# Edge records of eight, the run search on ScalarE, gathers held to VectorE's slots, and a LayerNorm tail with its centering done ahead

### Which function is being tuned?

```python
msg = x[src] + edge_attr_64                      # (400000, 64)
agg = segment_sum(msg, dst, num_segments=12500)  # dst is sorted
h = relu(agg @ W1 + b1)                          # (12500, 128)
y = x + (h @ W2 + b2)                            # (12500, 64)
out = (y - mean(y)) / sqrt(var(y) + 1e-5)        # over the 64 features
```

### What does the change do?

FINE goes from 16 to 8, so a record has half as many edges and a pass twice as many records; the searched range has twice as many entries. The search is a `Sign` activation on ScalarE with a summed output, which is twice the number found less the length of the range, so the fetch addresses the records in halves. VectorE only turns the sum into an address (`locate`); the search comes two slots earlier, and the fetch is issued one slot earlier than before. GpSimd's gathers of slot s wait until VectorE has made s slots. The weights are loaded after the last search, into its buffers. In the tail, W2's rows are centered once, and x (with b2) is centered for each block ahead of its use, so that `center` is one addition; for the blocks from the tenth on (five of 14) the final product is on VectorE. The order of the tail's instructions on ScalarE and VectorE changes: `square`, `relu` of the block after next, `root`; and `center`, `variance`, `invert`, `center_x` of four blocks on.

```diff
...
@@ -12,7 +12,7 @@
 TOP = 256
 CROWS = 88
 SLOT = 12
-FINE = 16
+FINE = 8
 RARE = 1e-7
 PACE = 7.0
 IN_FLIGHT = 3
@@ -197,11 +197,13 @@
     NU, NS, GROUPS = len(UNITS), len(SLOTS), len(RANGES)
     BLOCKS = UNITS[-1].block + 1
     assert UNITS[-1].first + UNITS[-1].nodes <= N and BLOCKS >= 4 and GROUPS <= P
-    SPAN = max(b - a for a, b in RANGES)
+    SPAN = -(-max(b - a for a, b in RANGES) // 2) * 2
     REC = 3 * FINE
     RUN = P // FINE
     PAD = max(0, max(RANGES[r // P][1] + RUN * j + RUN for r, (_, _, j) in enumerate(WINDOWS)) - CFINE)
-    assert PAD <= 5 * P
...
                 for g in later}
-    SEARCH_LOAD = at_slots([(max(0, TABLE_AT[g] - 13), g) for g in later])
-    SEARCH = at_slots([(max(0, TABLE_AT[g] - 6), g) for g in later])
+    SEARCH_LOAD = at_slots([(max(0, TABLE_AT[g] - 15), g) for g in later])
+    SEARCH = at_slots([(max(0, TABLE_AT[g] - 8), g) for g in later])
+    LOCATE = at_slots([(max(0, TABLE_AT[g] - 6), g) for g in later])
     SUBTRACT = at_slots([(max(0, TABLE_AT[g] - 1), g) for g in later])
     TURN_TABLE = at_slots([(TABLE_AT[g], g) for g in later])
     MULTIPLY, ADD_PARTS, TURN_SUMS, ADD_SUMS = {}, {}, {}, {}
...
     record_dram = nc.dram_tensor("edge_records", (CFINE + PAD, REC), i16, kind="Internal").ap()
+    record_halves = record_dram.rearrange("r (h k) -> (r h) k", h=2)
     most_dram = nc.dram_tensor("fine_most", (CFINE,), i16, kind="Internal").ap()
     chunk_dram = nc.dram_tensor("chunk_rows", (2, NCH), i32, kind="Internal").ap()
 
...
         chunk_out = sb("chunk_out", [ROWS, 2, TILES], i32)
-        w1_sb = sb("w1_sb", [P, HID])
-        w2_sb = sb("w2_sb", [HID, D])
+        w1_sb = most_b[0][:, 0:2 * HID].bitcast(f32)
+        w2_sb, b2_all = (most_b[1][:, 2 * k * D:2 * (k + 1) * D].bitcast(f32) for k in range(2))
+        assert SPAN >= max(2 * HID, 4 * D) and HID == P
         b1_sb = sb("b1_sb", [HID, 1])
-        b2_all = sb("b2_all", [P, D])
         eps = sb("eps", [P, 1])
+        w2_tot = sb("w2_tot", [HID, 1])
         less_top = sb("less_top", [P, 1])
         zero = sb("zero", [P, 1])
         below_half = sb("below_half", [P, 1])
...
         view = lambda k: arena[:, 2 * FN + FH * D * k:2 * FN + FH * D * (k + 1)].rearrange("p (h f) -> p h f", h=FH)
-        res, sq = ([view(2 * m + k) for k in range(2)] for m in range(2))
-        cen, outb = ([view(4 + 4 * m + k) for k in range(4)] for m in range(2))
-        assert 2 * FN + 12 * FH * D <= HI * PARTS * D // 2
+        sq = [view(k) for k in range(2)]
+        cen, outb = ([view(2 + 4 * m + k) for k in range(4)] for m in range(2))
+        assert 2 * FN + 10 * FH * D <= HI * PARTS * D // 2
         tot, var, std, rstd = ([keys[m // 2][:, (4 * (m % 2) + k) * FH:(4 * (m % 2) + k + 1) * FH] for k in range(4)] for m in range(4))
         x_kept = counts[BLOCKS % 2][:, :].bitcast(f32).rearrange("p (h f) -> p h f", f=D)
         TAIL = [(FH * b, FH) for b in range(FB - 1)] + [(HI - FREST - FH, FH // 2), (HI - FREST - FH // 2, FH // 2), (HI - FREST, FREST)]
-        NT = len(TAIL)
+        NT, BY_POOL, AHEAD = len(TAIL), 9, 4
         X_LOADS = [(0, 2 * FH), (2 * FH, FB // 2 * FH), (FB // 2 * FH, HI - 1)]
         loaded_by = lambda h, n: next(k for k, (_, end) in enumerate(X_LOADS) if h + n <= end or end == HI - 1)
         win_start = oh_lo[0][:, 0:2 * NWIN].bitcast(f32)
...
             sp.wait_ge(x_pad, 1)
             sp.dma_start(x_all[0:LAST, (HI - 1) * D:], x[(HI - 1) * P:, :]).then_inc(x_in, 16)
-            for half in range(2):
-                sp.dma_start(w1_sb[half * D:(half + 1) * D, :], w1).then_inc(weights_in, 16)
-            sp.dma_start(w2_sb[:, :], w2).then_inc(weights_in, 16)
-            sp.dma_start(b1_sb[:, :], b1.rearrange("(h o) -> h o", o=1)).then_inc(weights_in, 16)
-            sp.dma_start(b2_all[:, :], b2.rearrange("(o f) -> o f", o=1).broadcast_to([P, D])).then_inc(weights_in, 16)
             sp.wait_ge(chunk_made, 2)
             sp.dma_start(chunk_dram.rearrange("k (t s) -> t k s", t=ROWS), chunk_out[:, :, :]).then_inc(chunk_out_done, 16)
 
@@ -541,6 +543,12 @@
                         else:
                             load_counted(after)
 
+            sp.wait_ge(searched, GROUPS)
+            for half in range(2):
+                sp.dma_start(w1_sb[half * D:(half + 1) * D, :], w1).then_inc(weights_in, 16)
+            sp.dma_start(w2_sb[:, :], w2).then_inc(weights_in, 16)
+            sp.dma_start(b1_sb[:, :], b1.rearrange("(h o) -> h o", o=1)).then_inc(weights_in, 16)
+            sp.dma_start(b2_all[:, :], b2.rearrange("(o f) -> o f", o=1).broadcast_to([P, D])).then_inc(weights_in, 16)
             sp.wait_ge(block_summed, BLOCKS - 1)
...
-                sp.wait_ge(out_ready, b + 1)
+                if b < BY_POOL:
+                    sp.wait_ge(out_ready, b + 1)
+                else:
+                    sp.wait_ge(out_late, b + 1 - BY_POOL)
                 if h + n < HI:
                     sp.dma_start(out_v[:, h:h + n, :], outb[b % 4][:, 0:n, :]).then_inc(stored[b % 4], 16)
                 else:
...
                 iota(node_list[:, r:r + n * t], [[w, n], [0, t]], WINDOWS[r][0], lists_made)
-                iota(run_list[:, r:r + n * t], [[0, n], [RUN, t]], 0, lists_made)
+                iota(run_list[:, r:r + n * t], [[0, n], [2 * RUN, t]], 0, lists_made)
             for a, b in EVEN:
                 iota(node_t[:, a:b], [[P * WINDOWS[a * P][1], b - a]], WINDOWS[a * P][0], evens_made, WINDOWS[a * P][1])
             nc.gpsimd.memset(run_t[:, LISTED:], 0.0).then_inc(evens_made, 1)
@@ -620,14 +631,16 @@
                 pool.wait_ge(records_out, 48)
                 if g >= 2:
                     pool.wait_ge(tables_turned, g - 1)
-                pool.indirect_dma_start(records[g % 2][:, :], None, record_dram,
+                pool.indirect_dma_start(records[g % 2][:, :], None, record_halves,
                                         bass.IndirectOffsetOnAxis(ap=run_at[g % 2][:, 0:1], axis=0)
                                         ).then_inc(records_in[g % 2], 16)
 
             pool.wait_ge(taken["idx"], NTURNS["idx"])
             for s in range(NS + 1):
-                for g in SEARCH.get(s - 3, []):
+                for g in LOCATE.get(s - 2, []):
                     load_records(g)
+                if s and GATHERS_AT[s]:
+                    pool.wait_ge(slot_made, s)
                 for k, j in GATHERS_AT[s]:
                     gather(k, j)
                     if (k, j) == (2, 4):
@@ -655,7 +668,7 @@
                                                 bass.IndirectOffsetOnAxis(ap=idx_redo[:, j:j + 1], axis=0),
                                                 compute_op=ALU.add).then_inc(redo_gathered, 16)
 
-            for b, (h, n) in enumerate(TAIL):
+            for b, (h, n) in enumerate(TAIL[:BY_POOL]):
...
@@ -685,6 +698,17 @@
                 act.wait_ge(turned["idx"], g + 1)
                 nc.scalar.copy(idx_t[:, :].rearrange("p (t k) -> p k t", k=RT)[:, k:k + n, :],
                                ps[:, :, CROWS:ROWS]).then_inc(taken["idx"], 1)
+            def search(g):
+                a, b = RANGES[g]
+                act.wait_ge(most_in[g % 2], 16 * (g // 2 + 1))
+                if g >= 2:
+                    act.wait_ge(run_ready, g - 1)
+                nc.scalar.activation(most_b[g % 2][:, 0:b - a].bitcast(bf16), most_b[g % 2][:, 0:b - a], ACT.Sign, bias=node_half[:, g:g + 1], scale=-1.0,
+                                     accum_out=found[g % 2][:, 0:1]).then_inc(searched, 1)
+
+            act.wait_ge(list_kept, 4)
+            for g in range(EARLY_GROUPS):
+                search(g)
             for g, (k, n, ps) in enumerate(turns("rel")):
                 act.wait_ge(turned["rel"], g + 1)
                 nc.scalar.copy(rel_t[:, :].rearrange("p (t k) -> p k t", k=RT)[:, k:k + n, :], ps).then_inc(taken["rel"], 1)
@@ -739,6 +763,8 @@
                 nc.scalar.copy(degrees[0:n, b:b + 1], sums_ps[0:n, XC - 1:XC]).then_inc(degrees_kept, 1)
 
             for s in range(NS + 1):
+                for g in SEARCH.get(s, []):
+                    search(g)
                 for g in TURN_TABLE.get(s, []):
                     copy_tables(g)
                 for piece in SLOTS[s].pieces if s < NS else ():
@@ -778,12 +804,10 @@
             for b in range(2):
                 relu(b)
             for b in range(NT):
+                square(b)
                 if b + 2 < NT:
                     relu(b + 2)
-                square(b)
-                if b:
-                    root(b - 1)
-            root(NT - 1)
+                root(b)
 
         @block.vector
         def _(dve):
@@ -818,17 +842,15 @@
             nc.vector.tensor_copy(run_t[:, 0:LISTED], turn_ps[:, P:P + LISTED]).then_inc(list_kept, 1)
             dve.wait_ge(list_kept, 2)
             nc.vector.tensor_scalar(node_key[:, :], node_t[:, :], float(HI), -1.0, ALU.mult, ALU.add).then_inc(list_kept, 1)
-            dve.wait_ge(list_kept, 3)
-
```

(100 more changed lines are left out.)

### What did one profiled run look like?

How to read it: one execution, slowest core, us unless ns; L and a number is a source line. 1 busy time by engine, 2 the same in 40 slices (tenths; PEclk the granted TensorE clock), 3 DMA queues, 4 the chain that set the end, 5 groups by cost and what they waited for, 6 DMA issues and landing times.

```text
span 1434.8 us, 46133 instructions
## 1 busy us (share of the span) xinstructions
PE 1206.0 (84%) x18752; PEld 1100.0 (77%) x18753; DVE 1212.1 (84%) x2701; ACT 738.8 (51%) x935; POOL 966.2 (67%) x1045
## 2 busy tenths in 40 slices
PE   1258778788798998988988899999999999999994
PEld 1157767777688888878878888988898888988863
DVE  5299989888898898989989888988888999898545
ACT  3544423233454554555545466666666666666342
POOL 5477777777767777767766777776666777666342
PEclk8556698899999998999999999999999999999997
DMA  6634444444434444444443444344434443444422
GB/s 166 148 83 131 125 111 126 110 123 110 129 106 110 126 121 116 107 124 111 123 111 106 109 115 116 103 126 105 105 103 124 109 121 103 104 107 116 89 51 61
DMA packets 150054, 161.06 MB, mean 112 GB/s; under 512 B 42291, under 2 KB 134035, under 8 KB 149507
## 3 DMA queue, kind: packets, MB, share of 16 engines
q1 hardware_dynamic: 118229, 123.61, 29.3%
q0 software_dynamic: 31616, 34.50, 12.7%
HBM read 153.06 MB, written 4.93 MB: 110 GB/s over the span
## 4 chain that ended last, share of the span: by engine, by line
PE 29%; DMA 25%; POOL 23%; issue 15%; DVE 4%; ACT 3%; DVEq 0%; POOLq 0%; SPq 0%; ACTq 0%
DMA xmsg<-in_x,idx_t 23%; POOL xmsg L614 21%; PE sums_ps L1161 14%; PE counted_ps L1144 7%; PE chunk_ps L1126 7%; ACT counts L725 2%; POOL records L623 1%; DVE oh_key L941 1%; DMA records<-edge_records,run_at 1%; DVE oh_lo L937 1%; POOL x_parts L663 1%; DMA lists<-in_src 1%; DVE onehot L876 0%; PE turn_ps L1172 0%; PE counted_ps L1178 0%
## 5 line engine op out<-in xcount | busy, mean ns | idle before, releaser
L614 POOL DMA_INDIRECT xmsg<-in_x,idx_t x925 | 886.5, 958 | 370.7 <-issue 228.7
L725 ACT CAST counts<-counted_ps 128x784 bf16<-128x784 f32 (+2 forms) x728 | 616.8, 865 | 472.9 <-PE counted_ps L1144 466.7
L1144 PE MATMUL counted_ps<-oh_key,oh_lo 128*128 128x98 bf16 (+1 forms) x5264 | 578.9, 232 | 133.4 <-DVE oh_key L941 90.7
L1161 PE MATMUL sums_ps<-x_parts,counts 128*128 128x193 bf16 (+3 forms) x4900 | 629.0, 254 | 0.7
L1144 PEld LDWEIGHTS counted_ps<-oh_key,oh_lo 128*128 128x128 bf16 x5264 | 382.1, 103 | 188.7 <-DVE oh_key L941 124.7
L937 DVE TENSOR_TENSOR oh_lo<-chunk_ps,tables 128x768 bf16<-128x768 f16 (+3 forms) x622 | 443.6, 713 | 51.5 <-PE counted_ps L1144 41.6
L1161 PEld LDWEIGHTS sums_ps<-x_parts,counts 128*128 128x128 bf16 (+3 forms) x4900 | 455.5, 118 | 5.1 <-issue 4.1
L941 DVE TENSOR_TENSOR oh_key<-chunk_ps,tables 128x1176 bf16<-128x1176 f16 (+2 forms) x622 | 458.8, 738 | 0.0
L1126 PE MATMUL chunk_ps<-onehot,cmsg 128*64 128x16 f32 (+4 forms) x4400 | 165.8, 221 | 5.7 <-DVE lists L906 3.9
L1126 PEld LDWEIGHTS chunk_ps<-onehot,cmsg 128*64 128x64 f32 x4400 | 151.9, 146 | 22.0 <-issue 9.1
L876 DVE TENSOR_TENSOR onehot<-chunk_ps,rel_t 128x480 f32<-128x480 f32 (+6 forms) x313 | 134.6, 472 | 4.9
(11 more groups left out here) (111 smaller groups left out, 442.6 us busy)
## 6 DMA issues: line engine op xcount, KB each, us to landing
cmsg<-in_edge_attr SPq DMA_DIRECT2D x440, 160.0 KB
gmsg<-in_edge_attr SPq DMA_DIRECT2D x185, 160.0 KB
xmsg<-in_x,idx_t POOLq DMA_INDIRECT x925
out_nodes<-x_parts SPq DMA_DIRECT2D x11, 256.0 KB, 2.6
edge_records<-counts SPq DMA_DIRECT2D x1, 1500.0 KB
lists<-in_src SPq DMA_DIRECT2D x1, 1400.0 KB
lists<-in_dst SPq DMA_DIRECT2D x1, 1400.0 KB
records<-edge_records,run_at POOLq DMA_INDIRECT x42
```

The costliest lines, as they stand in the source:

```text
L614: pool.indirect_dma_start(xmsg[:, at * D:(at + 1) * D], None, x, bass.IndirectOffsetOnAxis(ap=idx_t[:, of:of + 1], axis=0)).then_inc(lande ...
L725: nc.scalar.copy(to.rearrange("p h (m n) -> p h m n", m=m), ps.rearrange("p m (n h) -> p h m n", h=HI)).then_inc(unit_kept, 1)
L1144: mm = nc.tensor.matmul(unit_ps[u][:, col:col + slot.key_cols], oh_lo[s % RING][:, n * P:(n + 1) * P], oh_key[s % RING][:, n * slot.key_co ...
L1161: mm = nc.tensor.matmul(sums_ps[0:n, 0:XC], counts[b % 2][:, h * P:h * P + n], x_parts[:, h * XC:(h + 1) * XC], start=(h == 0), stop=(h == ...
```

### How fast was the old version?

| | |
|---|---|
| median of three runs | 1441.09 us |
| profiled execution, its time | 1436.67 us |
| its span | 1434.8 us |
| busy share of PE, DVE, ACT, POOL | 84%, 84%, 51%, 67% |
| chain that ended last, by line | DMA xmsg 23%, POOL gathers L614 21%, PE L1161 14%, L1144 7%, L1126 7% |
| DVE in 75 to 400 us, 400 to 800, 800 to 1200 | 291.63, 361.13, 357.86 us busy |
| PE in the same | 254.73, 355.46, 375.90 us busy |
| ACT in the same | 117.75, 205.14, 257.99 us busy |
| last gather issued | 1338.64 us |
| POOL's final product (L663) of the first blocks begins | 1384.51, 1388.19, 1391.88 us |
| waits: DVE lows L839 for the records' DMA | 70.7 us in 21 waits, the longest 26.8 |
| waits: POOL xmsg L614 for the chunk sums on PE | 10.8 us in 23 waits |

### What did the forecast say?

GpSimd was taken as the loop's tightest engine, with VectorE and TensorE as co-limits. 1441 us less 10 in the loop plus 5 at the end gave 1436; possibly shorter record stalls made it 1433, range 1412 to 1452.

### Did it help?

The edit cost 2.8% of the run time.

The changed kernel takes 1482.28 us (median of ten runs, 1476.29 to 1488.46) against 1440.49 us before in the same series. The ratio is 1.0283, with an interval of 1.0257 to 1.0309: the change costs 2.8%, and the time lies 30 us above the predicted range.

A forecast was written before the change was run, and what follows sets the result against it.

The forecast's parts named there:

- GpSimd is the tightest engine: Loop: gathers start 1.25 us apart, so 925 gathers and 42 record fetches need 1207 of roughly 1275 us.
- GpSimd's floor: Loop: VectorE loses 70 us of work, but GpSimd's minimum time lets only about 15 us of that through.
- three groups fewer: Loop: fewer groups of edge records to fetch, a further gain of 4 us.
- give back about 10 us: Loop: holding gathers to VectorE's slots and placing searches ahead of evictions cost about 10 us of the gain.
- strongest way to the other side: Loop: GpSimd can't catch up after held gathers, searches stall evictions; 25 us more, 1455 us; slower by over 0.5%: 0.27.
- may shrink too: Loop: VectorE's stalls for records, 44 us, may get shorter; the forecast was set at 1433 us instead of 1436.
- 7% fewer passes: Loop: FINE 8 lifts a pass from 113 to 121 edges, so about 7% fewer passes are needed.
- 35 us less on VectorE's slots: Loop: fewer passes take some 35 us off the 902 us that VectorE spends on slots.
- 60 us of searches on ScalarE: Loop: ScalarE takes over the searches at twice the length, about 1.5 us each, 60 us in all, between evictions.
- 20 us less on TensorE: Loop: about 7% fewer passes save TensorE 20 us.
- forecast 4.6: Tail: a serial chain from centering to centering x makes the first eight blocks leave about 4.6 us apart, before 3.68.
- the prediction charged 5: Tail: slower first eight blocks, against shorter last ones and a quicker start, cost net 5 us.

### Why was the prediction wrong?

**The main cause.** The kernel became slower because an additional wait (GpSimd's, for VectorE's slots) stands ahead of nearly every slot's first gather, and because edge records of 8 cost more than their fewer passes save. The wait costs by being there: behind the landing that it needs (the end of the transfer of the gather three before), a gather starts after 0.26 us when it has no other wait, and after 0.76 us when it has a second one. With only the wait added, the kernel before goes from 1438.8 to 1476.7 us (ratio 1.0277). With both taken out of the changed kernel (no wait, records of 16), it takes 1441.0 us against 1439.8 us before (ratio 1.0003); the new tail is still in it. With the wait alone taken out it takes 1459.0 us (1.0153). The two shares don't simply add, since both act on the same queue: the wait costs 2.8% on the kernel before, and 1.3% on top of records of 8. A wait that is always true was tried with records of 8 only.

**That GpSimd is the tightest engine: right in the main.** Gathers that nothing disturbs start 1.25 us apart in every trace, 967 of them and of the record fetches make 1207 us, and the changed kernel's loss sits ahead of its last gather, which starts at 1396.0 us where it started at 1338.6. The prediction drew from it that GpSimd's floor lets about 15 us of VectorE's relief through, and 4 us more for three groups fewer. Nothing came through: with records of 16, the search on ScalarE and no wait, VectorE was 24.5 us less busy than before and the time the same. But GpSimd's own idle time isn't always paid either. With the real wait at every eighth slot only, it was held for 36 us and its last gather started 14 us later than without any wait, at the same time of the kernel; without the wait 26 us pass between the last gather and the last block of counts, and 19 in the kernel before, so there is room at the end.

**The step that failed: "give back about 10 us" for the wait and the searches.** The wait cost 19 us (1.3%) on top of the rest and 38 us alone, and the searches with the records of 8 another 18. The prediction's strongest way to the other side named the place (GpSimd has no lead left and can't catch up) but not the mechanism, and with 1455 us (its 25 us on top of 1433 would be 1458) not half the size. It took the wait for a hold: free where VectorE is ahead. But the same number of waits that were always true made the changed kernel take 1478.5 us, and the real wait at every eighth slot 1459.2 us, which is the time without any. The cost goes with the number of gathers that have a second wait, not with holding: with the always-true wait those gathers lost 73.5 us beyond the usual gap where they had lost 30.4 without it. Over all gathers and record fetches the idle time beyond the gap grew by 25 us (96.3 to 121.6 us between 80 and 1300 us), since GpSimd waits less for addresses when it is late anyway.

**How the loss goes round.** The record fetches stand in the same queue behind the gathers. As gathers fall behind, records land later and VectorE waits for them: 44 us in the loop before, 80 us with only the wait added, 81 us in the changed kernel. The prediction said that this stall "may shrink too"; it nearly doubled. These 37 us more of waiting are one reason why 37 us less slot work and 35 us less search on VectorE can't be seen in the time.

**The sizes of the work moved: mostly right, and beside the point.** Forecast: 7% fewer passes, 35 us less on VectorE's slots, 60 us of searches on ScalarE. Measured: 7.7%, 36.9 us (902.4 to 865.5), and 52.4 us in 38 searches and 7.4 us for reading their sums. Wrong: 20 us less on TensorE. Its counting matmuls stayed at 579 us, because 251 passes are now three nodes wide. In the changed kernel without the wait a pass takes 0.085 us with one node, 0.154 with two and 0.261 with three (65.5 us over 251). Per node that is 0.085, 0.077 and 0.087 us, so a wider pass saves TensorE nothing. The evictions rise from 728 to 770. The trace of the changed kernel without the wait, its PE groups by form from 1200 us on (busy us, mean ns, idle before):

```profile
L1192 PE MATMUL counted_ps<-oh_key,oh_lo 128*128 128x294 bf16 x251 | 65.5, 289 | 8.6 <-ACT counts L747 7.7
```

From 1132 us to the last slot TensorE is busy for 219 of 238 us there. VectorE's first slot operation waits for it in the three-node slots. This row is from the same trace, among the groups of VectorE from 1200 us on:

```profile
L975 DVE TENSOR_TENSOR oh_lo<-chunk_ps,tables 128x512 bf16<-128x512 f16 x62 | 25.9, 417 | 16.2 <-PE counted_ps L1192 15.2 <-issue 0.8
```

So part of VectorE's saving turned into a wait for TensorE: in the changed kernel its first slot operation waited 71.1 us for the counting matmuls in all, where it had waited 41.6.

**Records of 8: why they cost.** Taking them back gave 18 us (1459.0 to 1441.0 us). With the search on VectorE instead, records of 8 took 1448.4 us, so more than half of it comes from the search of twice the length in ScalarE's queue. The longest single wait is plain to see: the third group's search ran behind two copies of x, VectorE waited 6.5 us for it, and the 40th gather started 7.6 us late. Yet it is not where the time was lost, for with the search on VectorE the 300th gather is 7.4 us late too, against 8.0. The two traces part in the last fifth of the slots (237.0 us with the search on ScalarE, 230.4 on VectorE), where VectorE waits 8.2 us for four searches. This rests on one trace of each. What the rest comes from (the searched ranges of twice the bytes, the w=3 slots near the end, where 26 us pass from the last gather to the last block against 19 before, or the plan's shares of gathers per slot) was not told apart.

**The tail: chain right, net wrong.** The first eight blocks leave 4.36 us apart (forecast 4.6, though the terms that it named add up to 4.3; before 3.68). The timeline of VectorE in the changed kernel, one block:

```profile
1442.02 0.68 DVE L1083 TENSOR_TENSOR x_parts<-turn_ps,counts 128x512 f32<-128x512 f32 x1
1443.39 0.69 DVE L1088 TENSOR_REDUCE keys<-x_parts 128x8 f32<-128x512 f32 x1 [0.69 <-ACT x_parts L796]
1444.58 0.20 DVE L1093 RECIPROCAL keys<-keys 128x8 f32<-128x8 f32 x1 [0.51 <-ACT keys L801]
1444.70 0.64 DVE L964 TENSOR_REDUCE keys<-counts 128x8 f32<-128x512 f32 x1
1445.38 1.07 DVE L966 SCALAR_TENSOR_TENSOR counts<-keys,counts 128x512 f32<-128x512 f32 x1
1446.38 0.68 DVE L1083 TENSOR_TENSOR x_parts<-chunk_ps,counts 128x512 f32<-128x512 f32 x1
```

VectorE stands still for the square (0.69) and for relu and the root (0.51), and does the centering ahead in series with them; its second step takes 1.07 us and not 0.69. But the quicker start and the short last blocks repay nearly all of it: from the last block of counts to the last store the tail takes 70.4 us, 69.3 before. And a term was missing in the sum: with the last five products on VectorE, GpSimd is done early and the program ends 1.4 us after the last store is issued, not 8.1. With all products on GpSimd again (and no wait in the loop), the end stood 8.2 us behind its last instruction. The tail and the end together gain 5 to 6 us, where the prediction charged 5.

### What carries over to other kernels?

A wait that is always satisfied is not free on a queue that sets the time: count the waits ahead of each instruction of the busiest queue, above all where one becomes two, and put a coarse one (every eighth slot here) where a fine one seems natural. When a profile names a releaser, check that the count could have been missing at all, by setting the waiter's start against the count that it asks for; an always-true wait at the same places tells the cost of the instruction from that of the holding. And before moving work from one engine to another, ask which queue's order it enters: a search that VectorE did at once had to stand behind ScalarE's copies and evictions.

### What did the hardware show beyond that?

The second wait ahead of an indirect DMA cost 0.10 us on the mean, in the form of more and longer waits for the landing of the gather three before; a third cost nothing more that can be measured (1483.4 against 1478.5 us, intervals overlapping). The landing did not come later (2.77 us from the gather's start without the wait, 2.74 with it): the gather starts 0.26 us behind its last increment when that is its only wait, and 0.76 us behind it when there are two. With a gather every 1.25 us and three in flight, that half microsecond raised the share of the slots' first gathers that came late from 43 of 394 to 93 of 387.

Where GpSimd has the last work, the program ends 8 to 9 us after its last instruction: 9.1 us in the kernel before and in the kernel before with the wait, 8.2 us with all final products on GpSimd. Where GpSimd had finished 13.6 us before the end (the changed kernel), the end comes 1.4 us after the last store is issued.

A gather takes 3.0 to 4.0 us instead of 0.94 when it starts in a certain subtraction of VectorE (3.4 us each) whose two inputs are in SBUF. GpSimd's timeline of the changed kernel without the wait:

```profile
78.56 3.17 POOL L625 DMA_INDIRECT xmsg<-in_x,idx_t  x1 [0.30 <-DMA xmsg<-in_x,idx_t]
82.03 3.03 POOL L625 DMA_INDIRECT xmsg<-in_x,idx_t  x1 [0.31 <-issue]
```

VectorE's two subtractions run from 77.49 to 84.24 us there. Two more gathers, at 93.40 and 97.66 us, start in the next two; the kernel before and the changed one have four such gathers each, of 3.0 to 4.1 us. The page "SBUF — State Buffer" of the Trainium skill, in its section "Who interferes with whom", says that a VectorE instruction with two SBUF inputs contends with a GpSimd instruction that reads SBUF, and not with one that only writes it. It infers that such a VectorE instruction spares descriptor generation, which needs the write interface. These indirect gathers were not spared: by this trace they wait. They also read their offsets from SBUF, so the page's rule on reads may be what applies; no run here tells.
